# A block number's register load and the one-hot tiles in the sum stage of a two-layer graph network

## Chip, cores and metric

The kernel runs on one core of a Trainium2 chip. The metric is the time of one execution on the device, in microseconds (us). The kernel before took 5219.35 us, the median of three runs (5218.57 to 5224.21).

## What is computed

A graph has 6250 nodes with 128 features each and 206250 edges, sorted by destination. Two layers run, each followed by a residual sum and a layer norm:

```python
x = layernorm(x + attention(x, src, dst, W, a_left, a_right))   # softmax over the edges of each dst
msg = concat([x[dst], edge_attr_32, edge_attr_32_n2], axis=1)   # one row for each edge
agg = segment_sum(msg, src, num_segments=6250)
x = layernorm(x + 0.5 * (agg @ Wm + bm) + (x @ Wr + br))
```

The stage that the change touches is the last segment sum. By then every edge has a record of 128 values (its message already multiplied by the weights) in HBM, in the order of `src`.

## The kernel before

Nodes are taken in 49 blocks of 128. Edges are taken in items of up to 512, which lie in one block each: 453 items, four tiles (`CH = 4`) of 128 edges in each. Five stages follow one another, with a barrier between them: `setup_stage` (counts edges for each block and makes the tables that tell where each item begins and to which block it belongs), `first_layer_stage`, `record_stage` (makes the records and scatters them to HBM in the order of `src`), `sum_stage`, and `norm_store_stage`.

In the setup, VectorE makes `g.b128` (an item's block number times 128, on all partitions), `g.e0t` (the edge at which an item begins) and `g.bt` (the block's number, int32 on partition 0). That goes first for the destinations (`DST`) and then for the sources (`SRC`), and the operations are linked: each waits for the one before it (`link`). The last of them is `g.bt` for `SRC` (L384). The first layer on VectorE begins with the clearing of `g.acc` (L646).

In the sum stage, each engine walks through the items in order, in a loop whose body holds 12 items (two times `SLOTS = 6`), with a few items ahead of it and behind it.

- SP (L958 to L966) reads the item's first edge from `g.e0t` into a register (L962), waits until the item six earlier is summed, and issues the load of the records, 258 KB, into one of six buffers `rec` (L964).
- VectorE subtracts the block's first node from the records' node numbers: `rel`, 128x4 (L1015). It then makes the one-hot tiles j = 2 and 3 by comparing `g.iota` with a column of `rel` (L1024), in two tensor_scalar operations. Last, it adds the finished sum of the item two earlier from PSUM to its block's rows of `g.sums` (L1029). The block's number has to be in a register for that.
- ScalarE makes the tiles j = 0 and 1 (`EARLY = 2`): two Abs (L979), then one Relu over both (L983).
- TensorE multiplies each one-hot tile by its tile of records, four float32 matmuls into one PSUM bank of three (L999). It begins with VectorE's tiles and ends with ScalarE's. A matmul waits for its tiles by `s_hot_b` (VectorE) and `s_hot_a` (ScalarE).

The registers with the block numbers are loaded six at a time, in every sixth item, between `rel` and the comparisons:

```python
if isinstance(k, int) and k == 2 or c >= DEPTH and c % SLOTS == DEPTH:
    for ahead_by in range(1 if c < DEPTH else SLOTS):
        if item(i, c + ahead_by - 2):
            named[id(i), c + ahead_by] = dve.value_load(g.bt[0:1, SRC, ...], min_val=0, max_val=NB)
```

Of the kernel before, what the change touches and what calls it, by code (L numbers as in the profile page):

```python
# [25 lines left out]
P = 128  # L26
NB = (N + P - 1) // P
# [3 lines left out]
CH = 4  # L31
# [4 lines left out]
SLOTS = 6  # L36
DEPTH = 3
# [2 lines left out]
K = -(-(E // IT + NB - DEPTH) // SLOTS) * SLOTS + DEPTH  # L40
KC = K + 2 * SLOTS
LAG = 6
REST = 16
OUT = float(1 << KC.bit_length())
WRITTEN = NB // (2 * SLOTS) * 2
# [3 lines left out]
RW = D + 1  # L49
PARTS = 3  # L50
LAST = N - (NB - 1) * P
EARLY = 2
NG = 7
GC = 16
DL = 8
# [7 lines left out]
DST, SRC = 0, 1  # L63
# [3 lines left out]
f32, bf16, i32 = mybir.dt.float32, mybir.dt.bfloat16, mybir.dt.int32  # L67
ALU, ACT, AX = mybir.AluOpType, mybir.ActivationFunctionType, mybir.AxisListType
# [53 lines left out]
def item(i, c):  # L122

    return not isinstance(i, int) or 0 <= i * SLOTS + c < K


def setup_stage(nc, g, xt, w, wt, a2, src_h, dst_h):


    with ExitStack() as ctx:  # L130
# [17 lines left out]
        digit = g.first_words[:, DL * EC // 2:(DL // 2 + 1) * EC].bitcast(bf16).rearrange("p (n c) -> p n c", n=2)  # L148
# [21 lines left out]
        has = g.x_words[0:1, 4 * KC:5 * KC]  # L170
        turn = g.x_words[:, 5 * KC:6 * KC + 1].bitcast(i32)
        rests = g.x_words[:, 6 * KC + 1:7 * KC + 2]
        nth = g.x_words[:, 7 * KC + 2:8 * KC + 2]
# [13 lines left out]
        block = ctx.enter_context(nc.Block())  # L187
# [92 lines left out]
        def _(dve):  # L280
            chain = [0]

            def link(ins):

                chain[0] += 1
                ins.then_inc(s_chain, 1)
                dve.wait_ge(s_chain, chain[0])
# [65 lines left out]
            for a, cap in ((DST, EP - IT), (SRC, E)):  # L353
                fold(a)
                dve.wait_ge(s_tot, a + 1)
                link(nc.vector.tensor_copy(tot[:, a, :], ps[7][:, 0:NBP]))
                link(nc.vector.tensor_scalar(toti[:, a, :], tot[:, a, :], 1.0 if a == DST else 0.0, float(IT - 1), ALU.max, ALU.add))
                link(nc.vector.tensor_scalar(toti[:, a, :], toti[:, a, :], IT_BITS, None, ALU.arith_shift_right))
                link(nc.vector.tensor_copy(nit[:, a, :], toti[:, a, :]))
                link(nc.vector.tensor_tensor_scan(itend[:, a, :], g.ones[:, 0:NBP], nit[:, a, :], 0.0, ALU.mult, ALU.add))  # L360
                link(nc.vector.scalar_tensor_tensor(dlt[:, a, :], nit[:, a, :], -float(IT), tot[:, a, :], ALU.mult, ALU.add))
                if a == SRC:
                    link(nc.vector.tensor_tensor_scan(run[:, SRC, :], g.ones[:, 0:NBP], tot[:, SRC, :], 0.0, ALU.mult, ALU.add))
                    link(nc.vector.tensor_tensor(g.base[:, :], run[:, SRC, :], tot[:, SRC, :], ALU.subtract))

                for i, t in enumerate((itend, dlt)):
                    link(nc.vector.scalar_tensor_tensor(junk[:, :], t[:, a, :], 1.0, g.ident[:, 0:NBP], ALU.mult, ALU.mult,
                                                        accum_out=col[:, 2 * a + i:2 * a + i + 1]))
                if a == DST:
                    link(nc.vector.scalar_tensor_tensor(junk[:, 0:NB], tot[:, a, 1:NBP], 1.0, g.ident[:, 0:NB], ALU.mult, ALU.mult, accum_out=col[:, 4:5]))  # L370
                    link(nc.vector.tensor_scalar(spare[:, :], itend[:, a, NB - 1:NB], -1.0, float(K), ALU.mult, ALU.add))
                    link(nc.vector.tensor_copy(turn[:, :], g.iota[:, 0:KC + 1]))
                    link(nc.vector.tensor_scalar(turn[:, :], turn[:, :], REST.bit_length() - 1, None, ALU.arith_shift_right))
                    link(nc.vector.tensor_scalar(rests[:, :], turn[:, :], spare[:, 0:1], None, ALU.min))
                    link(nc.vector.tensor_tensor(nth[:, :], rests[:, 1:KC + 1], rests[:, 0:KC], ALU.subtract))
                    link(nc.vector.scalar_tensor_tensor(nth[:, :], nth[:, :], OUT, rests[:, 0:KC], ALU.mult, ALU.subtract))
                    link(nc.vector.tensor_tensor(nth[:, :], nth[:, :], g.iota[:, 0:KC], ALU.add))
                number = (nth, g.iota)[a]
                nc.vector.tensor_scalar(past[:, a, :], number[:, 0:KC], col[:, 2 * a:2 * a + 1], None, ALU.is_ge).then_inc(s_col, 1)
                dve.wait_ge(s_it, a + 1)  # L380
                link(nc.vector.tensor_copy(g.b128[:, a, :], ps[0][:, 0:KC]))
                link(nc.vector.scalar_tensor_tensor(e0f[:, a, :], number[0:1, 0:KC], float(IT), ps[1][0:1, 0:KC], ALU.mult, ALU.add))
                nc.vector.tensor_scalar(g.e0t[:, a, :], e0f[:, a, :], float(cap), None, ALU.min).then_inc(s_itc, 1)
                link(nc.vector.tensor_scalar(g.bt[:, a, :], g.b128[0:1, a, :], 1.0 / P, None, ALU.mult))  # L384
                if a == DST:
                    link(nc.vector.tensor_scalar(g.nid[:, :], g.b128[:, DST, :], g.part[:, 0:1], None, ALU.add))

                    dve.wait_ge(s_end, 1)
                    link(nc.vector.scalar_tensor_tensor(has[:, :], ps[2][0:1, 0:KC], tot[0:1, a, 0:1], e0f[:, a, :], ALU.add, ALU.subtract))
                    link(nc.vector.tensor_scalar(has[:, :], has[:, :], 0.0, float(IT), ALU.max, ALU.min))  # L390
                    link(nc.vector.tensor_scalar(g.filled[:, :], has[:, :], float(P - 1), None, ALU.add))
                    link(nc.vector.tensor_scalar(g.filled[:, :], g.filled[:, :], P.bit_length() - 1, None, ALU.arith_shift_right))

                    link(nc.vector.tensor_scalar(g.filled[:, 0:SLOTS], g.filled[:, 0:SLOTS], 1, None, ALU.max))
                    link(nc.vector.tensor_scalar(has[:, :], g.filled[:, :], 16.0, None, ALU.mult))
                    for s in range(SLOTS):
                        link(nc.vector.tensor_tensor_scan(e0f[:, a, s:KC:SLOTS], g.ones[0:1, 0:len(range(s, KC, SLOTS))], has[:, s:KC:SLOTS],
                                                          0.0, ALU.mult, ALU.add))
                    link(nc.vector.tensor_copy(g.moved[:, :], e0f[:, a, :]))
# [538 lines left out]
def sum_stage(nc, g):  # L938


    with ExitStack() as ctx:
# [7 lines left out]
        rel = sb("rel3", [P, DEPTH, CH])  # L949
        apart = sb("apart3", [P, 2, EARLY, P], bf16)  # L950
        hot = sb("hot3", [P, DEPTH, CH, P])
# [4 lines left out]
        block = ctx.enter_context(nc.Block())  # L956
# [46 lines left out]

        @block.vector
        def _(dve):
            named = {}

            def step(i, c):
                k = i * SLOTS + c
                u, v, s = c % DEPTH, (c - 2) % DEPTH, c % SLOTS  # L1010
                if item(i, c):
                    dve.wait_ge(rec_in[s], after(i, c, 16))
                    at_least(dve, s_sum, k - DEPTH + 1)
                    at_least(dve, s_apart, k - DEPTH + 1)
                    nc.vector.tensor_scalar(rel[:, u, :], rec[:, s, :, RW - 1], g.b128[:, SRC, bass.ds(k, 1)], None, ALU.subtract).then_inc(s_rel, 1)  # L1015
                if isinstance(k, int) and k == 2 or c >= DEPTH and c % SLOTS == DEPTH:
                    for ahead_by in range(1 if c < DEPTH else SLOTS):
                        if item(i, c + ahead_by - 2):
                            named[id(i), c + ahead_by] = dve.value_load(g.bt[0:1, SRC, bass.ds(k + ahead_by - 2, 1)], min_val=0, max_val=NB)
                b = bass.ds(named.pop((id(i), c)), 1) if item(i, c - 2) else None  # L1020
                if item(i, c):
                    dve.wait_ge(s_rel, k + 1)
                    for j in range(EARLY, CH):
                        hot_j = nc.vector.tensor_scalar(hot[:, u, j, :], g.iota[:, 0:P], rel[:, u, j:j + 1], None, ALU.is_equal)  # L1024
                    hot_j.then_inc(s_hot_b, 1)
                if b is not None:
                    dve.wait_ge(s_sum, k - 1)
                    at_least(dve, s_acc, k - 2)
                    nc.vector.tensor_tensor(g.sums[:, b, :], g.sums[:, b, :], ps_a[v][:, 0:D].unsqueeze(1), ALU.add).then_inc(s_acc, 1)  # L1029

            skewed(dve, step)
# [68 lines left out]
def gnn_two_layers(nc, xn, xt, w, wt, a2, wm, wr, bm, br, src_h, dst_h, meta_h, feat_h, out):  # L1100
    with ExitStack() as ctx:
        def sb(name, shape, dt=f32):
            return ctx.enter_context(nc.sbuf_tensor(name, shape, dt))

        g = Shared()
# [25 lines left out]
        g.e0t = sb("e0t", [1, 2, KC], i32)  # L1131
        g.bt = sb("bt", [1, 2, KC], i32)
        g.filled = sb("filled", [1, KC], i32)
        g.moved = sb("moved", [1, KC], i32)
        g.onesb = sb("onesb", [P, P], bf16)
        g.tri = sb("tri", [P, P], bf16)
# [38 lines left out]
```

## Time and profile before

| | us |
|---|---|
| median of the runs | 5219.35 |
| the profiled execution's own time | 5222.01 |
| its span, from the first to the last instruction | 5220.0 |
| VectorE busy in the span | 2891.7 (55%) |
| ScalarE busy | 2671.6 (51%) |
| matmuls of TensorE busy | 3472.8 (67%) |
| GpSimd busy | 3200.7 (61%) |

The profile is of one execution. An engine's busy time counts its own operations; register operations, branches, waits for semaphores and the issuing of DMAs are the sequencer's and don't count, but they have rows of their own, with a q behind the engine's name (DVEq, SPq). DVE is VectorE, ACT ScalarE, PE TensorE's matmuls, PEld its weight loads. "Idle before, releaser" is the idle time of the engine ahead of an instruction and what ended it; "issue" means that no semaphore did. The granted clock (PEclk) is TensorE's, as a share of 2.4 GHz.

### The profile page before, as it was taken

The page shows a single profiled execution, that of the slowest core. Times are in us where ns is not written, and L with a number is a line of the kernel's source. Part 1 is how long each engine was busy: PE and PEld are TensorE (multiplying, and loading weights), DVE is VectorE, ACT ScalarE, POOL GpSimd, SP SyncE. Part 2 cuts the span into 40 slices and gives each one's busy share as a digit, 9 for nine tenths or more (in the row PEclk, how much of TensorE's full clock was granted, in tenths as well). Part 3 has the DMA queues.
Part 4 walks back from the last instruction along what each step waited for, and adds up shares of the span by engine and source line. Part 5 has one row for each costly group of instructions (what it writes and reads, how often), then busy time and mean ns, then how long its engine had stood idle before and what let it go on. Part 6 is the DMA issues. An engine that isn't in the chain of part 4 may idle for free. (4 is left out here: it accounts for less than half of the span.)

```text
span 5220.0 us, 148839 instructions
## 1 busy us (share of the span) xinstructions
PE 3472.8 (67%) x31371; PEld 3132.9 (60%) x31372; DVE 2891.7 (55%) x14684; ACT 2671.6 (51%) x6767; POOL 3200.7 (61%) x3302
## 2 busy tenths in 40 slices
PE   4667667676666666776666666666666665666665
PEld 4666666665666666666555565555555555666665
DVE  6777677766666666675444444444444443444445
ACT  3666666665555555564444344333333334555555
POOL 3777777777777777577777777777777770000000
PEclk7776777766666767698887778778778877778877
DMA  4222222222222222256656656555565654555554
GB/s 114 54 54 54 54 54 55 54 55 55 55 55 55 55 55 55 65 140 140 139 139 139 135 139 136 132 132 133 132 133 133 133 128 130 138 141 139 140 140 122
DMA packets 766526, 535.90 MB, mean 103 GB/s; under 512 B 553853, under 2 KB 567108, under 8 KB 766144
## 3 DMA queue, kind: packets, MB, share of 16 engines
q1 hardware_dynamic: 661376, 316.99, 30.3%
q0 software_dynamic: 104896, 216.58, 14.5%
q14 instruction: 224, 1.84, 0.1%
q8 instruction: 30, 0.49, 0.0%
HBM read 419.96 MB, written 115.07 MB: 102 GB/s over the span
## 5 line engine op out<-in xcount | busy, mean ns | idle before, releaser
L740 POOL DMA_INDIRECT records<-rec,to x1639 | 1624.3, 991 | 516.7 <-issue 459.1
L469 POOL DMA_INDIRECT rows<-node_table,meta x1639 | 1567.2, 956 | 517.2 <-issue 468.0
L836 PE MATMUL ps_g<-wm,feat 128*128 128x128 f32 x3624 | 1009.2, 369 | 0.0
L763 ACT ACTIVATE apart<-dsts,nid 128x512 bf16<-128x512 int32 x453 | 326.9, 722 | 1133.3 <-DMA feat<-feat_h 1132.8
L552 PE MATMUL ps_o<-rows,wgt 128*128 128x130 f32 x3624 | 772.8, 378 | 85.5 <-DVE wgt L643 79.3
L999 PE MATMUL ps_a<-rec,hot 128*128 128x128 f32 x3624 | 574.9, 336 | 304.6 <-DVE hot L1024 304.6
L999 PEld LDWEIGHTS ps_a<-rec,hot 128*128 128x128 f32 x3624 | 560.6, 249 | 318.9 <-DVE hot L1024 161.4
L867 DVE TENSOR_SCALAR rel<-meta,b 128x4 f32<-128x4 int32 x453 | 120.8, 267 | 1123.3 <-DMA feat<-feat_h 1123.1
L835 PE MATMUL ps_g<-first,hot_t 128*128 x5436 | 741.8, 255 | 0.0
L552 PEld LDWEIGHTS ps_o<-rows,wgt 128*128 128x128 f32 x3624 | 662.1, 273 | 105.5 <-DVE wgt L643 99.1
L836 PEld LDWEIGHTS ps_g<-wm,feat 128*128 128x128 f32 x3624 | 724.9, 248 | 0.0
L534 PE MATMUL ps_x<-identb,rows 128*128 128x128 bf16 x3624 | 393.7, 274 | 488.9 <-DMA rows<-node_table,meta 460.0
L534 PEld LDWEIGHTS ps_x<-identb,rows 128*128 128x128 bf16 x3624 | 300.0, 125 | 566.8 <-DMA rows<-node_table,meta 525.6
L820 PE MATMUL ps_p<-of,tri 128*128 128x200 bf16 x453 | 129.3, 286 | 709.9 <-DVE of L905 708.9
L484 ACT ACTIVATE apart<-iotab,rel 128x128 bf16<-128x128 bf16 x1812 | 576.4, 389 | 48.5 <-DVE rel L576 48.5
L835 PEld LDWEIGHTS ps_g<-first,hot_t 128*128 128x128 bf16 x5436 | 536.8, 117 | 51.8 <-issue 0.4
L592 DVE CUSTOM_DVE_ANT_0 seen<-ps_x,hot_t 128x512 bf16<-128x512 f32 x453 | 313.2, 691 | 434.2 <-PE ps_x L534 283.6
L820 PEld LDWEIGHTS ps_p<-of,tri 128*128 128x128 bf16 x453 | 45.3, 100 | 798.7 <-DVE of L905 719.7
L979 ACT ACTIVATE apart<-iotab,rel 128x128 bf16<-128x128 bf16 x906 | 311.7, 391 | 375.7 <-DVE rel L1015 373.9
L1024 DVE TENSOR_SCALAR hot<-iota,rel 128x128 f32<-128x128 f32 x906 | 218.5, 283 | 321.8 <-issue 308.0
L504 ACT ACTIVATE hot_t<-ps_t 128x512 bf16<-128x512 bf16 x453 | 269.9, 596 | 243.7 <-PE ps_t L525 215.9
L499 ACT ACTIVATE sc<-sc 128x4 f32<-128x4 f32 x453 | 93.0, 205 | 431.0 <-DVE sc L611 385.8
(195 smaller groups left out, 5839.9 us busy)
## 6 DMA issues: line engine op xcount, KB each, us to landing
rec<-records SPq DMA_DIRECT2D x453, 258.0 KB, 2.8
dsts<-dst_h SPq DMA_DIRECT2D x453, 256.0 KB
feat<-feat_h SPq DMA_DIRECT2D x453, 128.0 KB
rows<-node_table,meta POOLq DMA_INDIRECT x1639
records<-rec,to POOLq DMA_INDIRECT x1639
meta<-meta_h SPq DMA_DIRECT2D x907, 4.0 KB
node_table<-second SPq DMA_DIRECT2D x1, 3275.0 KB, 20.9
xt_sb<-xt SPq DMA_DIRECT2D x1, 3200.0 KB, 12.5
```

What stands on the lines that cost most here:

```text
L469: pool.indirect_dma_start(out=rows[:, s, j, :], out_offset=None, in_=g.table_d, in_offset=bass.IndirectOffsetOnAxis(ap=meta[:, s, j, 0:1], ...
L484: apart_j = nc.scalar.activation(apart[:, j, :], g.iotab[:, :], ACT.Abs, bias=rel[:, c % 2, j:j + 1])
L504: nc.scalar.activation(hot_t[:, c % 2, :], ps_t[c % 2][:, :], ACT.Copy).then_inc(s_hot_t, 1)
L534: mm = nc.tensor.matmul(ps_x[u][:, j * P:(j + 1) * P], parts[:, h:h + 1].to_broadcast([P, P]), g.identb[:, :], start=h == 0, stop=h == 1)
L552: mm = nc.tensor.matmul(ps_o[u][:, 0:SW], wgt[:, u, j, :], rows[:, (c - 2) % SLOTS, j, 0:SW], start=j == 0, stop=j == CH - 1)
L592: nc.vector.tensor_tensor_reduce(seen[:, v, :], ps_x[v][:, :], hot_t[:, v, :], 1.0, 0.0, ALU.mult, ALU.max, mx[:, v, 0:1]).then_inc(s_max, 1)
L740: pool.indirect_dma_start(out=g.rec_d, out_offset=bass.IndirectOffsetOnAxis(ap=to[:, s, j:j + 1], axis=0), in_=rec[:, s, j, :], in_offset= ...
L763: nc.scalar.activation(apart[:, :], dsts[:, c % SLOTS, :], ACT.Abs, bias=g.nid[:, bass.ds(k, 1)], scale=-1.0).then_inc(s_apart, 1)
L835: nc.tensor.matmul(to_j, hot_t[:, u, j * P:(j + 1) * P], g.parts[:, bass.ds(b, 1), h, :], start=h == 0, stop=False)
L836: mm = nc.tensor.matmul(to_j, feat[:, s, j * P:(j + 1) * P], g.wm2[:, :], start=False, stop=True)
L979: apart_j = nc.scalar.activation(apart[:, c % 2, j, :], g.iotab[:, :], ACT.Abs, scale=-1.0, bias=rel[:, u, j:j + 1])
L999: mm = nc.tensor.matmul(ps_a[u][:, 0:D], hot[:, u, j, :], rec[:, s, j, 0:D], start=j == EARLY, stop=j == EARLY - 1)
```

## The change

The setup makes a table `g.packed` more: for each item, the block numbers of it and of the three items behind it, six bits each, in one integer. VectorE in the sum stage loads one such register for every four items (and one for the first item alone) and takes an item's block number out of it by a shift and a mask. `EARLY` becomes 1: ScalarE makes one one-hot tile of an item (one Abs, and one Relu over one tile), and VectorE makes three, in a single tensor_tensor comparison over 3 x 128 elements in place of two tensor_scalar operations over 128 each.

```diff
+DIGIT = 6
+PACK = 4
+PACKED_ONES = sum(1 << DIGIT * n for n in range(PACK))
...
-EARLY = 2
+EARLY = 1
...
                 link(nc.vector.tensor_scalar(g.bt[:, a, :], g.b128[0:1, a, :], 1.0 / P, None, ALU.mult))
+                if a == SRC:
+                    link(nc.vector.tensor_scalar(has[:, :], g.b128[0:1, a, :], 1.0 / P, None, ALU.mult))
+                    for n in range(1, PACK):
+                        link(nc.vector.scalar_tensor_tensor(has[:, 0:KC - n], g.b128[0:1, a, n:KC], float(1 << DIGIT * n) / P, has[:, 0:KC - n],
+                                                            ALU.mult, ALU.add))
+                    link(nc.vector.tensor_copy(g.packed[:, :], has[:, :]))
...
         def _(dve):
-            named = {}
+            held = {}
+
+            def block_of(i, c):
+
+                if c == 0 or (c - 1) % PACK == 0:
+                    held[0] = dve.value_load(g.packed[0:1, bass.ds(i * SLOTS + c, 1)], min_val=0, max_val=NB * PACKED_ONES)
+                nth = (c - 1) % PACK if c else 0
+                digit = (held[0] >> (DIGIT * nth)) & ((1 << DIGIT) - 1)
+                return bass.ds(nc.s_assert_within(digit, 0, NB, skip_runtime_bounds_check_because="each digit is a block's number, at most NB"), 1)
...
-                if isinstance(k, int) and k == 2 or c >= DEPTH and c % SLOTS == DEPTH:
-                    for ahead_by in range(1 if c < DEPTH else SLOTS):
-                        if item(i, c + ahead_by - 2):
-                            named[id(i), c + ahead_by] = dve.value_load(g.bt[0:1, SRC, bass.ds(k + ahead_by - 2, 1)], min_val=0, max_val=NB)
-                b = bass.ds(named.pop((id(i), c)), 1) if item(i, c - 2) else None
+                b = block_of(i, c - 2) if item(i, c - 2) else None
                 if item(i, c):
                     dve.wait_ge(s_rel, k + 1)
-                    for j in range(EARLY, CH):
-                        hot_j = nc.vector.tensor_scalar(hot[:, u, j, :], g.iota[:, 0:P], rel[:, u, j:j + 1], None, ALU.is_equal)
-                    hot_j.then_inc(s_hot_b, 1)
+                    nc.vector.tensor_tensor(hot[:, u, EARLY:CH, :], g.iota[:, 0:P].unsqueeze(1).to_broadcast([P, CH - EARLY, P]),
+                                            rel[:, u, EARLY:CH].unsqueeze(2).to_broadcast([P, CH - EARLY, P]), ALU.is_equal).then_inc(s_hot_b, 1)
```

## Rows read from the trace of the kernel before

**Rows 1.** Groups by line, 4170 to 5220: count | busy, mean ns | idle before, releasers.

```profile
L999 PE MATMUL ps_a<-rec,hot 128*128 128x128 f32 x3624 | 574.9, 336 | 304.6 <-DVE hot L1024 304.6
...
L979 ACT ACTIVATE apart<-iotab,rel 128x128 bf16<-128x128 bf16 x906 | 311.7, 391 | 375.7 <-DVE rel L1015 373.9
L1024 DVE TENSOR_SCALAR hot<-iota,rel 128x128 f32<-128x128 f32 x906 | 218.5, 283 | 321.8 <-issue 308.0 <-DVE rel L1015 0.4
L983 ACT ACTIVATE hot<-apart 128x256 f32<-128x256 bf16 x453 | 188.7, 416 | 17.2
```

**Rows 2.** Timeline of VectorE in the sum stage: start us, duration us, instruction [idle before].

```profile
4605.36 0.23 DVE L1015 TENSOR_SCALAR rel<-rec,b 128x4 f32<-128x4 f32 x1 [0.48 <-PE ps_a L999]
4609.71 0.48 DVE L1024 TENSOR_SCALAR hot<-iota,rel 128x128 f32<-128x128 f32 x2 [4.12 <-issue]
...
4614.85 0.28 DVE L1029 TENSOR_TENSOR second<-second,ps_a 128x128 f32 x1
4615.08 0.23 DVE L1015 TENSOR_SCALAR rel<-rec,b 128x4 f32<-128x4 f32 x1
4615.35 0.48 DVE L1024 TENSOR_SCALAR hot<-iota,rel 128x128 f32<-128x128 f32 x2
4615.74 0.28 DVE L1029 TENSOR_TENSOR second<-second,ps_a 128x128 f32 x1
...
4628.52 0.23 DVE L1015 TENSOR_SCALAR rel<-rec,b 128x4 f32<-128x4 f32 x1 [0.50 <-PE ps_a L999]
```

**Rows 3.** Line L1019, 4605 to 4611: count, ns least/median/greatest, first and last start.

```profile
L1019 DVEq FUSED_REGOPS  x11: 57/183/190, 4605.4 to 4609.3; - x11
L1019 DVEq TENSOR_LOAD <-bt x6: 299/300/313, 4605.5 to 4609.0; - x6
```

**Rows 4.** Timeline of VectorE in the first layer, around one register load.

```profile
1200.38 0.68 DVE L643 SCALAR_TENSOR_TENSOR wgt<-sc,hot 128x512 f32<-128x512 f32 x1
1201.22 0.69 DVE L592 CUSTOM_DVE_ANT_0 seen<-ps_x,hot_t 128x512 bf16<-128x512 f32 x1 [0.17 <-issue]
```

**Rows 5.** A group of VectorE by line in the record stage, 2400 to 4170.

```profile
L905 DVE TENSOR_TENSOR of<-iota,blk 128x200 bf16<-128x200 f32 x379 | 135.0, 356 | 0.0
```

**Rows 6.** Timeline of VectorE in the setup, and the start of the first layer.

```profile
52.55 0.65 DVE L375 TENSOR_TENSOR x<-x 128x465 f32<-128x465 f32 x1
...
61.99 0.39 DVE L390 TENSOR_SCALAR x<-x 1x465 f32<-1x465 f32 x1
...
78.58 5.47 DVE L646 MEMSET first<- 128x6500 f32 x1 [1.93 <-issue]
```

**Rows 7.** Timeline of SP, four stretches: start, from first issue's start to last's end, count.

```profile
4325.27 5.82 SPq L964 DMA_DIRECT2D rec<-records  x6
...
4605.35 1.72 SPq L964 DMA_DIRECT2D rec<-records  x2
...
4605.35 2.95 SPq L964 DMA_DIRECT2D rec<-records  x3
...
4613.96 5.27 SPq L964 DMA_DIRECT2D rec<-records  x5
```

**Rows 8.** DMA issues, 4330 to 5180: count, KB each, median us to landing.

```profile
rec<-records SPq DMA_DIRECT2D x448, 258.0 KB, 2.8
```

**Rows 9.** Windows: length, busy (instructions) of PE, PEld, DVE, ACT, POOL, PEclk, DMA share, GB/s.

```profile
4613.50:4617.00 3.50, 3.50 (x33) 3.50 (x32) 2.41 (x12) 3.32 (x11) 0.00 (x0) 1.00 0.67 188
4617.50:4620.00 2.50, 0.00 (x0) 0.00 (x0) 0.00 (x0) 0.16 (x1) 0.00 (x0) 1.00 0.78 192
4621.00:4626.00 5.00, 5.00 (x24) 5.00 (x25) 3.39 (x15) 3.91 (x11) 0.00 (x0) 0.50 0.23 69
3084.00:3092.00 8.00, 4.78 (x63) 4.25 (x59) 3.99 (x24) 3.67 (x6) 6.17 (x7) 1.00 0.48 115
4400.00:4600.00 200.00, 131.87 (x836) 128.48 (x836) 94.36 (x418) 111.52 (x313) 0.00 (x0) 0.80 0.51 140
```

**Rows 10.** Line L1029: count, ns least/median/greatest, first and last start.

```profile
L1029 DVE TENSOR_TENSOR second<-second,ps_a x453: 276/286/293, 4331.6 to 5186.4; 128x128 f32 x151
```

More of the change, by code:

```diff
@@ L1133, in gnn_two_layers @@
         g.filled = sb("filled", [1, KC], i32)
+        g.packed = sb("packed", [1, KC], i32)
         g.moved = sb("moved", [1, KC], i32)
```

## The prediction

> **What bounds the kernel now.** I read the page's 40 slices first: GpSimd falls silent for the last sixth of the span, and there the sum stage runs. I then grouped the instructions of that stage by line [rows 1]. The reader is to see two idle times that are nearly the same: the matmuls of L999 sat idle 304.6 us for the one-hot tiles of L1024, and VectorE sat idle 308.0 us ahead of L1024 for "issue", that is, for nothing that a semaphore tells of. The other engines follow this one stall. The timeline of VectorE shows its shape [rows 2]: from rel at 4605.36 to the comparison at 4609.71 pass 4.35 us, where in a plain item (4615.08 to 4615.35) it is 0.27. It comes twice in twelve items, which take 23.16 us (rel at 4605.36 to rel at 4628.52), 1.93 us an item. The sequencer's rows of L1019 fill the stall: six register loads, the first and last of which start at 4605.5 and 4609.0, so 0.70 us from one to the next, with a read of 0.30 us and register operations of up to 0.19 us in each [rows 3]. They run one after another, and VectorE's next instruction stands behind them.
>
> **The change, part by part.**
>
> Loads. Twelve loads in twelve items become three (115 in all: 37 turns of the double loop at 3, and 4 outside). The six cost 4.35 - 0.27 = 4.08 us, 0.68 each, so three should cost 2.0 us. A single load can be seen in the first layer: from the start of L643 to the start of L592 are 0.84 us, with 0.17 us of idle time put down to issue [rows 4]; the rest lay beside L643's own 0.68 us. A load then costs 0.68 us behind the 0.22 us operation rel, and I take that.
>
> Digits. Every item now shifts and masks a register. No row shows this. Below it costs nothing: it stands between rel and the comparison, where the sequencer waits 0.27 us for rel anyway. Above, 0.19 us an item, the longest register operation of [rows 3], with nothing hidden. I take zero: a shift and a mask are nearest to the line's short register operation, 0.06 us [rows 3], and two of those fit the gap.
>
> Comparison. Two tensor_scalar of one tile each become one tensor_tensor of three tiles, 384 elements. The nearest of this form with the same two broadcasts is L905, 356 ns for 200 elements [rows 5]; a two-source operation of 465 elements takes 0.65 us (L375 in [rows 6]). That is 0.294 us for 265 more elements, 1.11 ns each, and 0.356 + 184 x 1.11 ns = 0.56 us against the pair's 0.48 us. The accumulation starts 0.09 us before the comparison ends (4615.35 + 0.48 against 4615.74), so it starts 0.47 us after the comparison does, where it was 0.39. The Trainium skill ("VectorE: DVE Perf Modes", section "Mode 2×_2P — use both read ports for one tensor") speaks against this part: an fp32 operation with one tensor source may give two results a cycle, one with two sources may not; as an estimate from its 0.96 GHz, the two old tiles stream for 0.13 us and the three new ones for 0.40 us, 0.27 us more an item and not 0.08, which would bring VectorE's twelve items below to 16.5 us. The sum goes by the rows.
>
> VectorE in sum. A plain item: 0.27 us from rel to the comparison, 0.47 to the accumulation, 0.23 to the next rel (4614.85 to 4615.08), 0.97 us. Twelve of them 11.6, three loads 2.0, and the loop's back edge 0.53 (0.48 us of idle time ahead of rel at 4605.36, where in a plain item rel starts 0.05 before the accumulation's 0.28 us are over): **14.2 us for twelve items**, where they took 23.16. With the digits at their upper end it is 16.5.
>
> ScalarE. Two Abs and a Relu of two tiles become one Abs (391 ns) and a Relu of one tile, at most the old 416 ns [rows 1]: 0.81 us an item, less than VectorE's 0.97. It finishes 0.27 + 0.39 + 0.42 = 1.08 us after rel; TensorE now takes the three VectorE tiles first and asks for ScalarE's at 0.27 + 0.56 + three quarters of an item's 0.85 us, 1.47. It is covered; were that cover gone, TensorE would wait some 0.2 us an item.
>
> What is late next: SP's queue. SP reads a register too, one for each item, ahead of each load of records. When it isn't held up, five issues stand in 5.27 us, and a third issue after two adds 2.95 - 1.72 = 1.23 us; the last issue lasts 5.27 - 4 x 1.23 = 0.35, so the two that stand across the back edge are 1.37 apart [rows 7]. Twelve issues take 11 x 1.23 + 1.37 = **14.9 us**, 1.242 an item. That is above VectorE's 14.2, and it now sets the pace. Can SP run free? It issues the load of an item when the sum of six items earlier is done. From issue to landing are 2.8 us [rows 8], then 0.27 + 0.56 + 0.85 and some 0.3 us for the last matmul's end and the semaphores: 4.8 us, with VectorE's lag after a load and a back edge (0.68 + 0.53, less what it gains on SP) below 6, against six items of 1.242, 7.45 us. So yes.
>
> TensorE and the transfers. An item has 3624 / 453 = 8 matmul records [rows 1]. At a granted clock of 1.00, 33 records filled 3.5 us, 0.85 us an item; at 0.50 (1.2 GHz, the lower level), 24 filled 5.0, 1.67 us [rows 9]. At the full clock TensorE is faster than SP. The transfers took 0.51 of the 16 engines through 200 us, in which 836 / 8 = 104.5 items passed [rows 9], 0.98 us an item: below 1.242 too.
>
> Setup. Five linked operations on one partition are added at VectorE's end of the setup: a tensor_scalar and a copy at 0.39 us (L390's price), three scalar_tensor_tensor at 0.65 us (the price of L375, as two-source operations), some 0.03 us between them, together 2.9 us. Nothing covers them: VectorE's next row is the clearing of the first layer's sums after the barrier (L646, 1.93 us of issue ahead of it) [rows 6].
>
> **The sum.** The stage begins with SP's first issue at 4325.27; the first six take 5.82 us, less 0.35 over five gaps, 1.09 each [rows 7]. So 5 x 1.09 + 447 x 1.242 = 560.6 us to the last issue, 5.1 us more until its sum is accumulated, and 1.5 us that I add for the first items, which run at the low clock: it ends 567.2 us after it began, at 4892.5. Before, the last accumulation began at 5186.4 and lasted 0.29 [rows 10]: 294.2 us are saved, 2.9 given back, 291.3 net. The profiled execution's span of 5220.0 us becomes 4928.7; what lies around it (its own time is 5222.01) doesn't change. The median of the runs shown, 5219.35, is 2.66 below that execution, and 291.3 less gives **4928**.
>
> **Rivals.**
>
> VectorE remains the bound. If the digits' register work isn't hidden, or the wide comparison is dearer, twelve items take 15 to 16.5 us; at 16.5 it is 37.25 x (16.5 - 14.9) = 60 us more, 4988; halfway, about 4950. For it: the margin is only 0.7 us in 14.9. Against it: the sequencer idles in the 0.27 us where the digit's work falls. 25 in 100.
>
> TensorE's clock. If the granted clock stayed at the lower level through the stage, an item would take 1.67 us: 453 x (1.67 - 1.242) = 194 us more, 5122. Against it: the fall to 0.50 comes behind the stall (TensorE idle from 4617.5 to 4620 at a clock of 1.00, then 5 us at 0.50), and the stalls go; in the record stage a stretch of 8 us with TensorE busy for 4.78 kept 1.00 throughout [rows 9]. For it: TensorE will be busy 0.85 of each 1.242 us, with a short gap in every item. By the Trainium skill ("TensorE: Matmul & The Clock Gate", section "A second HAM failure mode: psum-queue depth-cycling") such frequent short idles can make the clock swing between its levels; the row of the record stage speaks against that here. 7 in 100.
>
> The stall is one fixed price. If 4.08 us is what an interruption costs however many registers it reads, three in twelve items are worse than two: 11.6 + 12.2 + 0.53 = 24.4 us for twelve, 37.25 x (24.4 - 23.16) = 46 us slower, and 2.9 of setup: 5268. It decides where one load costs over (23.16 - 11.6 - 0.5) / 3 = 3.7 us. The six separate reads 0.70 us apart [rows 3] and the single one of the first layer [rows 4] speak against it. 2 in 100.
>
> The change does nothing for the time, because VectorE waited there for something that comes late anyway: 5222 with the setup's part. The sequencer's rows fill the stall without a hole. 1 in 100.
>
> **How the numbers follow.** The forecast keeps 65 in 100. Below, SP's own pitch is a floor: without the 1.5 us and the setup's part it gives 4924, and I set 4920. Above, the range takes in most of the VectorE case and ends at 4975; past it lie that case's upper end, the clock and the slow cases, some 15 in 100. A difference of 0.2% (10 us) is about what a measurement of this kernel can tell from none. Faster by more than that: 0.97; same 0.01; slower 0.02.
>
> **What would show it.** The loads on VectorE's sequencer fall from 453 to 115, and its idle time for issue from 308 us to some 80. The new comparison takes about 0.56 us. VectorE then waits at rel for the landing of records, and SP no longer for TensorE's sums: its issues stand 1.23 us apart nearly throughout. The granted clock is near 1.00 in the stage, the last accumulation is near 4895, and the first layer begins 2.9 us later. I am wrong if SP still waits for sums most of the time, if rel never waits for records, if the clock stays at 0.50, or if a single load holds VectorE for much over 0.7 us.

## The result, and the profile after

The changed kernel took 4952.47 us, the median of four runs (4946.52 to 4955.77), beside 5219.69 us for the kernel before (now the median of four runs too): a ratio of 0.9485, with an interval of 0.9469 to 0.9502, 267 us less. The profiled execution took 4955.77 us, its span 4953.7.

Groups by line, 4170 to 4960 of the changed kernel (columns as in [rows 1]; L1008 is the old L999, L1036 the comparison, L988 and L992 ScalarE's Abs and Relu, L1032 rel):

```profile
L1008 PE MATMUL ps_a<-rec,hot 128*128 128x128 f32 x3624 | 475.3, 284 | 133.1 <-DVE hot L1036 128.8
...
L1036 DVE TENSOR_TENSOR hot<-iota,rel 128x384 f32<-128x384 f32 x453 | 252.8, 558 | 82.3 <-DVE rel L1032 70.7
L988 ACT ACTIVATE apart<-iotab,rel 128x128 bf16<-128x128 bf16 x453 | 181.8, 401 | 267.6 <-DVE rel L1032 263.5
L992 ACT ACTIVATE hot<-apart 128x128 f32<-128x128 bf16 x453 | 140.2, 309 | 17.2
...
L1032 DVE TENSOR_SCALAR rel<-rec,b 128x4 f32<-128x4 f32 x453 | 102.5, 226 | 97.6 <-DMA rec<-records 90.0 <-issue 3.3 <-PE ps_a L1008 0.7
```

The 308 us of issue ahead of the comparison are gone, and with them more than half of TensorE's wait. New is the last row: VectorE waits at rel for records to land. (26.0 of its 90.0 us lie ahead of the first item; the kernel before had 22.8 us of such a wait there and 1.1 in all the rest.) The register loads are now 115 (line L1020, columns as in [rows 3]):

```profile
L1020 DVEq TENSOR_LOAD <-packed x115: 300/304/323, 4339.7 to 4918.4; - x115
```

The timeline of VectorE, which answers to [rows 2], around two loads (the items at 4612.89 and 4617.94) and twelve items on:

```profile
4612.89 0.23 DVE L1032 TENSOR_SCALAR rel<-rec,b 128x4 f32<-128x4 f32 x1 [0.37 <-DMA rec<-records]
4613.71 0.56 DVE L1036 TENSOR_TENSOR hot<-iota,rel 128x384 f32<-128x384 f32 x1 [0.59 <-DVE rel L1032]
...
4614.39 0.22 DVE L1032 TENSOR_SCALAR rel<-rec,b 128x4 f32<-128x4 f32 x1
4614.64 0.56 DVE L1036 TENSOR_TENSOR hot<-iota,rel 128x384 f32<-128x384 f32 x1
...
4615.31 0.22 DVE L1032 TENSOR_SCALAR rel<-rec,b 128x4 f32<-128x4 f32 x1
...
4617.94 0.23 DVE L1032 TENSOR_SCALAR rel<-rec,b 128x4 f32<-128x4 f32 x1 [0.49 <-DMA rec<-records]
...
4633.22 0.23 DVE L1032 TENSOR_SCALAR rel<-rec,b 128x4 f32<-128x4 f32 x1 [0.37 <-DMA rec<-records]
```

A load holds the comparison until 0.82 us after rel (4612.89 to 4613.71), where a plain item needs 0.25: this load costs 0.57 us. (From 4400 to 4880 VectorE sat idle 58.1 us behind rel, 93 times: 0.62 us, where a plain item has 0.03, so about 0.6 for a load on average.) A plain item takes 0.92 (4614.39 to 4615.31). Twelve items take 15.28 us (4617.94 to 4633.22) in place of 23.16. What sets that pace stands in the timeline of SP (as [rows 7]):

```profile
4610.90 6.51 SPq L973 DMA_DIRECT2D rec<-records  x6
...
4617.08 1.99 SPq L973 DMA_DIRECT2D rec<-records  x2
...
4618.73 1.72 SPq L973 DMA_DIRECT2D rec<-records  x2
```

Six issues in a row stand 1.235 us apart, (6.51 - 0.34) / 5; the two ahead of and behind the turn of the loop stand 1.65 (4617.08 to 4618.73) and 1.38 apart, so twelve take 10 x 1.235 + 1.65 + 1.38 = 15.38 us. SP waits for nothing: from 4400 to 4880 its list of waits is empty, where before it had 275 us for TensorE's sums through the stage. The windows show the rest (columns as in [rows 9]): TensorE's granted clock is 1.00 through these 560 us, where 200 us of the kernel before had 0.80, and the transfers fill 0.74 of their engines.

```profile
4350.00:4910.00 560.00, 457.86 (x3507) 416.85 (x3507) 413.87 (x1315) 311.28 (x876) 0.00 (x0) 1.00 0.74 206
```

### The profile page after: what moved, and what is told of

Read it like the earlier page. It is cut to its first block and busy times, and to the rows that moved or that the text cites. A ratio compares the mean times of both kernels' runs of the same rounds, so it can differ in the third digit from the quotient of the medians.

```text
span 4953.7 us, 147382 instructions
## 1 busy us (share of the span) xinstructions
PE 3360.7 (68%) x31371; PEld 2990.1 (60%) x31372; DVE 2903.1 (59%) x14236; ACT 2505.2 (51%) x6314; POOL 3203.7 (65%) x3302
## 5 line engine op out<-in xcount | busy, mean ns | idle before, releaser
L493 ACT ACTIVATE apart<-iotab,rel 128x128 bf16<-128x128 bf16 x1812 | 576.5, 390 | 51.3 <-DVE rel L585 51.3
L1008 PE MATMUL ps_a<-rec,hot 128*128 128x128 f32 x3624 | 475.3, 284 | 133.1 <-DVE hot L1036 128.8
L1008 PEld LDWEIGHTS ps_a<-rec,hot 128*128 128x128 f32 x3624 | 432.8, 191 | 175.5 <-DVE hot L1036 130.3
L988 ACT ACTIVATE apart<-iotab,rel 128x128 bf16<-128x128 bf16 x453 | 181.8, 401 | 267.6 <-DVE rel L1032 263.5
L652 DVE SCALAR_TENSOR_TENSOR wgt<-sc,hot 128x512 f32<-128x512 f32 x453 | 310.1, 685 | 0.0
```

Of the source, the lines that this page charges most:

```text
L493: apart_j = nc.scalar.activation(apart[:, j, :], g.iotab[:, :], ACT.Abs, bias=rel[:, c % 2, j:j + 1])
L652: nc.vector.scalar_tensor_tensor(wgt[:, u, :, :], sc[:, u, 3, :].unsqueeze(2).to_broadcast([P, CH, P]), MOST, hot[:, (c - 2) % DEPTH, :, : ...
L1008: mm = nc.tensor.matmul(ps_a[u][:, 0:D], hot[:, u, j, :], rec[:, s, j, 0:D], start=j == EARLY, stop=j == EARLY - 1)
```

## The experiments

"Stage" is the time from the first issue of records to the end of the last accumulation in the sum stage: 4325.27 to 5186.7 before (861.4 us), 4334.56 to 4920.4 in the changed kernel (585.9), in the one profiled execution of each run. Theory S says that SP's issues set the pace; rival V, which gives about the same time for this change, says VectorE.

**One more register load on VectorE (e1).**

```diff
+                if c == 6:
+                    dve.value_load(g.packed[0:1, bass.ds(i * SLOTS + c, 1)], min_val=0, max_val=NB * PACKED_ONES)
```

> The changed kernel with one more register load on VectorE in every twelve items, in a step that had none. Its sum stage took 585.9 us (SP's first issue to the end of the last accumulation), 15.38 us for twelve items. Theory S (SP's issues set the pace): VectorE needs about 14.2 us for twelve items and 14.9 with the extra load, still below 15.38, so the stage stays at 585 to 588 us and the time at 4953, within 6. Rival V (VectorE sets the pace): 38 loads at 0.68 us come on top, the stage takes about 612 us and the kernel about 4978.

Stage 585.1 us; 4948.47 us, ratio 0.9481 (0.9465 to 0.9497). The 38 further loads, which have rows of their own (L1022, a read of 0.30 us in each), cost nothing. V falls.

**SP's loop turns twice as often (e2).**

```diff
-            ahead(sp, load)
+            for c in range(SLOTS):
+                load(0, c)
+            with sp.Fori(0, LOOPS - 1) as i:
+                for c in range(SLOTS, 2 * SLOTS):
+                    load(i, c)
+            for c in range(SLOTS, SLOTS + DEPTH):
+                load(LOOPS - 1, c)
```

> The changed kernel with SP's loop turning every six items in place of every twelve; nothing else differs. Theory S: a turn makes two of SP's gaps longer (1.64 and 1.38 us in place of 1.236), 0.55 us in all, so 37 turns more cost about 20 us: stage about 606 us, kernel about 4973. Rival V: SP has room to spare, the stage stays at 586 us and the kernel at 4953.

Stage 605.5 us, 19.6 more, 0.53 for each of 37 turns; 4969.92 us, ratio 0.9523 (0.9507 to 0.9539). Time added to SP alone comes out in full.

**The two halves of the change by themselves (e3, e4).** In e3 only the loads change; in e4 only the comparison and `EARLY`.

```diff
 e3, against the changed kernel, and the reverse in e4, against the kernel before
-EARLY = 1
+EARLY = 2
-                    nc.vector.tensor_tensor(hot[:, u, EARLY:CH, :], ...).then_inc(s_hot_b, 1)
+                    for j in range(EARLY, CH):
+                        hot_j = nc.vector.tensor_scalar(hot[:, u, j, :], g.iota[:, 0:P], rel[:, u, j:j + 1], None, ALU.is_equal)
+                    hot_j.then_inc(s_hot_b, 1)
```

> The change of the register loads alone: VectorE makes two one-hot tiles in two comparisons and ScalarE two, as before the change. Theory S: the stage stays at about 586 us and the kernel at 4953, within 6, since SP's queue is untouched. Rival V: VectorE's plain item falls from 0.97 to 0.89 us, 1.0 us in twelve items, and the stage to about 550 us, the kernel to about 4917.

> The kernel before with the wide comparison and ScalarE's single tile alone; the register loads stay in sixes. Theory S: the two stalls of 4.1 us in twelve items stay, TensorE falls to its lower clock behind each as before, and nothing is won: stage 861 us within 15, kernel 5220 within 15. Rival: if the lighter ScalarE or the single comparison gave part of the gain, the kernel is below 5200.

e3: stage 584.0 us, 4947.02 us, ratio 0.9477 (0.9461 to 0.9493), which overlaps that of the whole change. e4: stage 871.1 us, 5233.07 us, ratio 1.0026 (1.0016 to 1.0036), a little slower than before. Its stall is the old one, with TensorE waiting 284.8 us for it. Waits from 4330 to 5185 (who, for what: us in total, times, longest us):

```profile
DVE hot L1023 <- issue: 302.5, 74, 4.2
```

The whole gain is the loads'; the comparison gave nothing here.

**Half of SP's issues on another queue (e5 to e8).** SP issues the even items' loads, and GpSimd (e5, e8) or ScalarE (e6, e7) the odd ones; e7 and e8 have two tiles on each of VectorE and ScalarE.

```diff
             def load(i, c):
                 s, k = c % SLOTS, i * SLOTS + c
+                if s % 2:
+                    return
...
+        @block.gpsimd
+        def _(pool):
+            def load(i, c):
+                s, k = c % SLOTS, i * SLOTS + c
+                if s % 2 == 0:
+                    return
+                e0 = pool.value_load(g.e0t[0:1, SRC, bass.ds(k, 1)], min_val=0, max_val=E)
+                at_least(pool, s_sum, k - SLOTS + 1)
+                pool.dma_start(rec[:, s, :, :], ...).then_inc(rec_in[s], 16)
+            ahead(pool, load)
 e6, e7: the same load in ScalarE's step, behind its Relu
+                load(i, c + 5)
```

> The changed kernel with the odd items' record loads issued from GpSimd's queue, which has nothing to do in this stage; SP issues the even ones. Theory S: SP no longer sets the pace, VectorE does, at 13.6 to 14.2 us for twelve items (by the steps now seen: 12 x 0.95, three loads at 0.56 to 0.68, a back edge of 0.5), in place of 15.33. The stage is 37.25 x 13.9 + 15 = about 533 us (520 to 545) and the kernel about 4900. Rival T (the transfers themselves, at 0.74 of the 16 engines, or TensorE set the pace): the stage stays above 575 us.

> The same split, with the odd items issued from ScalarE's queue five items ahead. Theory S: again VectorE's 13.6 to 14.2 us for twelve items, stage about 533 us (520 to 550), kernel about 4900; ScalarE's own 0.71 us an item leaves room for a register load and an issue in every second item. Rival: its wait for TensorE's sum, in order with its tiles, makes the tiles late, and the stage gains less than half of that.

> The register loads changed and the odd items' loads on ScalarE's queue, but two one-hot tiles on each engine, as before the change. Theory S with VectorE next in line: its plain item is 0.87 and not 0.95 us, twelve items 12.6 to 13.2, stage about 495 us (485 to 515), kernel about 4862. Against it: ScalarE's two tiles take 1.1 us an item, and with the issues it may become the bound: then the stage is above 530 us.

> The same two tiles on each engine, with the odd items' loads on GpSimd's queue. Theory S with VectorE next in line: stage about 495 us (485 to 515), kernel about 4862. If the wide comparison was no burden, it equals the run with three tiles on VectorE, about 533 us.

| run | stage us | us | ratio, interval |
|---|---|---|---|
| e5 | 550.2 | 4924.66 | 0.9426 (0.941 to 0.9442) |
| e6 | 556.3 | 4928.71 | 0.9431 (0.9416 to 0.9447) |
| e7 | 706.6 | 5077.97 | 0.9716 (0.97 to 0.9733) |
| e8 | 536.0 | 4910.15 | 0.9393 (0.9377 to 0.9409) |

With SP relieved, the stage gets shorter in e5, e6 and e8, so S holds; but all four are slower than I expected, and e7's stage is longer than the changed kernel's. In e7 the time is that of the rival in which ScalarE becomes the bound, but not by work: it is busy for 136 of 200 us. The mechanism is the one that I named for e6: ScalarE's wait for a sum, which stands in order with its tiles, makes TensorE wait for the tiles. In e6 ScalarE waits so too, 112.2 us in the same stretch. Waits of e7, 4400 to 4820:

```profile
ACT apart L998 <- PE ps_a L1021: 125.2, 135, 1.2
PE ps_a L1021 <- ACT hot L1002: 121.7, 135, 1.2
```

In e5, loads take longer to land, 3.8 and 3.9 us where it was 2.9, and both queues wait for sums (GpSimd's for 325.5 us, SP's for 192.1), VectorE for records. DMA issues and then a wait, 4400 to 4820:

```profile
rec<-records POOLq DMA_DIRECT2D x174, 258.0 KB, 3.9
rec<-records SPq DMA_DIRECT2D x174, 258.0 KB, 3.8
```

```profile
DVE rel L1046 <- DMA rec<-records: 26.8, 47, 1.7
```

Why they take longer was not tried by itself. That two are issued close together is not enough: in e6 the two queues issue 0.5 us apart (4600.04 and 4600.55), and the loads land after 2.7 and 2.9 us. In e5 they come in bursts, five in 2.6 us (4602.89 to 4605.53) and then none for 4 us.

An item's load, tiles and sum then no longer seemed to fit into the time of six items. That asked for more buffers. (e8's stage is 14 us shorter than e5's: with SP relieved and six buffers, three tiles on VectorE cost something.)

**The same with twelve buffers (e9: three tiles on VectorE; e10: two).**

```diff
-        rec = sb("rec3", [P, SLOTS, CH, RW])
+        rec = sb("rec3", [P, 2 * SLOTS, CH, RW])
...
-                at_least(sp, s_sum, k - SLOTS + 1)
+                at_least(sp, s_sum, k - 2 * SLOTS + 1)
```

> The split between SP's and GpSimd's queues, with twelve buffers for records in place of six (three tiles on VectorE, one on ScalarE). With six buffers the split left VectorE waiting for records (26.8 us in 420) though both queues waited for sums: two loads at a time landed 3.8 us after their issue in place of 2.9, so six items' loads, tiles and sums no longer fit. Theory B (the buffers' round trip bounded the split): those waits go, VectorE's own work is left, 13.6 to 14.2 us for twelve items in place of 14.39; stage 520 to 542 us in place of 550, kernel about 4902. Rival: transfers or TensorE bound it, and the stage stays above 547 us.

> The same twelve buffers with two tiles on each of VectorE and ScalarE. Theory B: VectorE's 12.6 to 13.0 us for twelve items, or ScalarE's 12.4 to 13.0 (1.03 to 1.08 us an item), in place of 13.96; stage 485 to 505 us in place of 536, kernel about 4870. Rival: transfers or TensorE bound it, and the stage stays above 525 us.

e9: stage 505.0 us, 4869.34 us, ratio 0.9328 (0.9312 to 0.9343). e10: 506.2 us, 4871.24 us, 0.9331 (0.9316 to 0.9347). Theory B holds: VectorE's waits for records are gone, and e9 runs at VectorE's own pace. A plain item takes 0.93 us (rel at 4603.03 to rel at 4603.96), and what VectorE still waits for, from 4400 to 4780, are the register loads and, once in each turn of its loop, some 0.4 us that the profile puts down to a sum:

```profile
DVE hot L1062 <- DVE rel L1058: 48.9, 86, 0.6
...
DVE rel L1058 <- PE ps_a L1034: 10.7, 29, 0.4
```

e9 came out below the expected 520, since I had put a plain item at 0.95 us and a load at up to 0.68. In e10 ScalarE is nearly full, 187 of 200 us, and TensorE's busy time is as high, 193; which of the two holds it there was not tried. The transfers fill 0.81 of their engines (0.83 in e9). Windows of e10 (columns as in [rows 9]; ACT is the fourth):

```profile
4400.00:4600.00 200.00, 193.17 (x1450) 175.81 (x1449) 158.83 (x726) 187.24 (x544) 48.81 (x91) 1.00 0.81 239
```

Both beat the two kernels of this case, by the same amount within their intervals.

## Why the prediction came out as it did

The bound and its cause were right, and so was what comes next: SP's queue. The range held the time; the point, 4928, was 24 us low.

**The step that failed** is SP's pitch. The prediction put the gap "across the back edge" at 1.37 us and all others at 1.23, 14.9 us for twelve items. Two gaps are long at a turn, 1.65 and 1.38, and twelve items take 15.38. The 1.65 was in the trace of before as well, next to waits for sums, and I took it for one. From the first issue of the stage to the last, SP took 578.2 us where 560.6 was forecast: 17.6 of the 18.7 us by which the stage's saving, 275.5 us, fell short of 294.2. A turn, which the prediction had at 1.37 - 1.23 = 0.14 us, cost 0.53 in e2, where it was measured by itself.

**Loads.** Forecast 0.68 us each, measured 0.57 in the row above and about 0.6 on average. Part of a load lies beside rel: its register read begins at 4613.0, while rel runs from 4612.89 to 4613.12. Six in a row hide that part once, a single load each time. The Trainium skill ("DMA: Bandwidth & Descriptors", section "Latency and other measured facts") has a floor of about 600 ns for such a load; the 0.57 to 0.6 us that it adds on VectorE's path are near that, though the row of the read itself has 0.30 us (L1020).

**Digits.** Taken as free, and free, but not where the prediction put them. The shift and the mask, 45 ns each (L1041), run at 4614.7 and 4614.8, beside the comparison that begins at 4614.64, and not in the 0.25 us ahead of it. The accumulation starts 0.48 us after the comparison does (4614.64 to 4615.12), where 0.47 was forecast.

**Comparison.** 0.56 us forecast, 558 ns measured. That is 0.08 us more than the pair's 0.48; the 0.27 us more of the estimate that the prediction sets beside it did not come. ScalarE's 0.40 + 0.31 us stayed below the bound of 0.81.

**VectorE in sum.** 14.2 us forecast; e9, where it sets the pace, shows less: 505 us for 453 items, 1.11 an item or 13.4 for twelve, ends included. So the margin to SP was nearly 2 us and not 0.7, and the rival of VectorE as the bound, whose halfway case (4950 in the prediction; by its own price, half of 60 us, 4958) lay nearer to the measured time than my forecast, was wrong: e1 and e3 show it. The time alone would have spoken for it.

**Clock.** Forecast near 1.00, and it was 1.00 through 560 us, with TensorE idle for up to about 1.2 us behind a load. By the Trainium skill ("TensorE: Matmul & The Clock Gate", section "A second HAM failure mode: psum-queue depth-cycling") short idles that come often can make the clock swing; in these rows they did not.

**Setup.** 2.9 us forecast. The five operations run from 75.78 to 78.58, 2.8 us (timeline of VectorE):

```profile
75.78 0.39 DVE L389 TENSOR_SCALAR x<-b 1x465 f32<-1x465 f32 x1
76.20 1.95 DVE L391 SCALAR_TENSOR_TENSOR x<-b,x 1x464 f32<-1x464 f32 x3
78.19 0.39 DVE L393 CAST packed<-x 1x465 int32<-1x465 f32 x1
80.52 5.47 DVE L655 MEMSET first<- 128x6500 f32 x1 [1.94 <-issue]
```

**The rest.** In the profiled execution the sum stage begins 9.3 us later than before (4334.56 against 4325.27), and the first layer only 1.9 (80.52 against 78.58, as the setup's earlier part was 0.9 us shorter). The other 7.3 us arose in code that the change leaves alone, and they don't come each time: in e1, e2 and e3, whose code up to the stage is that of the changed kernel, it begins at 4326.44, 4329.59 and 4329.62, 5 to 8 us earlier. So they are a difference between executions, whose cause was not tried, and no fixed cost of the change. The stage's 18.7 us and the 6.4 us ahead of it (9.3 less the 2.9 forecast) are the 25 us by which the saving of the profiled execution fell short of the forecast.

## What to carry to other kernels

When a stall goes, price the sequencers too, the queue that issues the transfers above all: a DMA whose address is read into a register can cost more time to issue than to move. Take a queue's pitch from a stretch where it waits for nothing, over a whole turn of its loop. And where two theories give the same time, add work to one suspect: time that comes out in full names the bound, and time that vanishes clears it.

## What the runs showed of the hardware

SP needed 1.235 us for one load with a register read, a wait and an issue, and 0.53 to 0.56 us more for a turn of its loop, while the transfer took 0.74 x 560 us / (3507 / 8 items) = 0.95 us of the 16 engines. By the Trainium skill ("DMA: Bandwidth & Descriptors", section "Issuing engines are not separate DMA queues") several issuing engines only save the sequencer's time, which is usually small beside the transfer. Here SP's 1.235 us were more than the 0.95 of the engines, though less than the 2.9 us from issue to landing: issuing from two queues, with buffers to match, took the stage from 585.9 to 505.0 us. A load landed after 2.9 us with SP alone, after 2.7 to 2.9 with SP and ScalarE issuing (e6), and after 3.2 (e8) to 4.3 us (e9) with SP and GpSimd.
